# Local attention: dividing a pair of heads by its row sums in one VectorE instruction of 768 columns instead of four

**Profiler page.** How to read it: one execution, slowest core, us unless ns; L and a number is a source line. 1 busy time by engine, 2 the same in 40 slices (tenths; PEclk the granted TensorE clock), 3 DMA queues, 4 the chain that set the end, 5 groups by cost and what they waited for, 6 DMA issues and landing times.

```text
span 3530.7 us, 58337 instructions
## 1 busy us (share of the span) xinstructions
PE 3456.5 (98%) x20452; PEld 2423.6 (69%) x20452; DVE 2573.7 (73%) x7101; ACT 2312.5 (65%) x5077; POOL 742.2 (21%) x882
## 2 busy tenths in 40 slices
PE   7899999999999999999999999999999999999997
PEld 4566776767776667777667777667767667767665
DVE  4577777777777777777777777777777777777764
ACT  2466766766766766766766766766666766666764
POOL 2221222121222122222112222112222212222111
PEclk8899999999999999999999999999999999999999
DMA  5210111111111101111101111101111101111000
GB/s 170 34 24 15 19 31 31 31 25 17 21 31 31 31 21 18 25 31 31 31 21 18 25 31 31 31 21 18 25 31 31 31 17 18 29 31 25 7 7 10
DMA packets 99201, 99.56 MB, mean 28 GB/s; under 512 B 9568, under 2 KB 97504, under 8 KB 98912
## 3 DMA queue, kind: packets, MB, share of 16 engines
q1 hardware_dynamic: 97552, 93.36, 15.2%
q10 hardware_dynamic: 1360, 2.47, 0.2%
HBM read 36.02 MB, written 8.39 MB: 13 GB/s over the span
## 4 chain that ended last, share of the span: by engine, by line
PE 88%; DVE 6%; ACT 4%; issue 2%; DMA 0%; POOL 0%; SPq 0%; POOLq 0%; ACTq 0%; DVEq 0%
PE ps L1114 14%; PE ps L1009 12%; PE ps L1125 8%; PE ps L1090 6%; PE ps L1023 6%; PE ps L1080 5%; PE ps L1069 5%; PE ps L1058 4%; PE ps L924 4%; PE ps L914 3%; PE ps L897 3%; PE ps L1043 3%; PE ps L868 3%; ACT attn_area L746 3%; PE ps L860 2%; PE ps L949 2%
## 5 line engine op out<-in xcount | busy, mean ns | idle before, releaser
L625 POOL TENSOR_TENSOR inv<-ssq_f,minus_half 128x16 f32<-128x16 f32 x128 | 419.4, 3276 | 1057.2 <-DVE ssq_f L1320 1057.1
L746 ACT ACTIVATE attn_area<-attn_area,f_nb,inv 128x128 f32<-128x128 f32 (+1 forms) x1024 | 546.1, 536 | 117.4 <-DVE f_nb L1348 116.6
L1114 PE MATMUL ps<-feed_area,w_s 128*128 128x256 f32 x2560 | 606.1, 382 | 4.2 <-DVE feed_area L1383 3.7
L1114 PEld LDWEIGHTS ps<-feed_area,w_s 128*128 128x128 f32 x2560 | 467.4, 190 | 88.0 <-issue 25.4
L1257 DVE TENSOR_REDUCE c_mx<-ps 128x2 f32<-128x512 f32 x512 | 348.7, 687 | 134.5 <-PE ps L897 132.5
L699 ACT ACTIVATE cond_area<-ps 128x512 f32<-128x512 f32 x512 | 298.9, 592 | 62.4 <-PE ps L914 59.1
L1344 DVE CUSTOM_DVE_ANT_0 attn_area<-ps,cst 128x128 f32<-128x128 f32 (+1 forms) x1024 | 303.4, 351 | 43.3 <-issue 41.2
L1394 DVE SCALAR_TENSOR_TENSOR feed_area<-ps,b_s,feed_area 128x256 f32<-128x256 f32 (+1 forms) x448 | 213.7, 477 | 138.8 <-ACT feed_area L772 123.0
L1125 PE MATMUL ps<-feed_area,w_s 128*128 128x256 f32 x1280 | 293.9, 381 | 0.3 <-DVE feed_area L1394 0.3
L1359 DVE TENSOR_SCALAR attn_area<-attn_area,f_inv 128x128 f32<-128x128 f32 (+1 forms) x1024 | 258.0, 315 | 9.1
L470 DVE COPY attn_area<-ps 128x384 f32<-128x384 f32 x256 | 141.8, 554 | 165.5 <-PE ps L1069 165.4
(11 more groups left out here) (144 smaller groups left out, 6516.0 us busy)
## 6 DMA issues: line engine op xcount, KB each, us to landing
cond_area<-cond_area SPq DMA_DIRECT2D x384, 128.0 KB, 4.6
res_rows<-in_x SPq DMA_DIRECT2D x32, 256.0 KB, 2.7
out<-res_rows SPq DMA_DIRECT2D x32, 256.0 KB, 2.1
x_rows<-in_x SPq DMA_DIRECT2D x31, 256.0 KB, 2.7
f_rows<-in_side SPq DMA_DIRECT2D x31, 256.0 KB, 3.0
wqkv_s<-in_wqkv SPq DMA_DIRECT2D x2, 1536.0 KB, 9.7
cond_area<-cond_area SPq DMA_DIRECT2D x128, 6.0 KB
w_s<-in_w SPq DMA_DIRECT2D x2, 768.0 KB, 12.3
```

Of the source, the lines that this page charges most:

```text
L625: nc.gpsimd.tensor_tensor(inv[:, l, t, :], ssq_f[:, l, t, :], minus_half[:, :], ALU.pow).then_inc(SL[l]["inv_norm"], 1)
L746: nc.scalar.activation(soft[:, h % SOFT, lo:hi], soft[:, h % SOFT, lo:hi], ACT.Exp, bias=f_nb[:, l, q, h:h + 1], scale=inv[:, l, q, h:h + ...
L1114: last = mm(ps[:, N0 + f % 2, c * N:(c + 1) * N], w1_s[:, l, k, lo:lo + P], hn[:, k, :], start=(k == 0), stop=(k == KD - 1))
```

**Starting point.**

| | before |
|---|---|
| time, median of 3 runs | 3531.86 us (3531.86 to 3533.28) |
| span of the profiled execution | 3530.7 us |
| TensorE (PE) busy | 3456.5 us, 98% |
| VectorE (DVE) busy | 2573.7 us, 73% |
| ScalarE (ACT) busy | 2312.5 us, 65% |
| GpSimd (POOL) busy | 742.2 us, 21% |
| chain that ended last | PE 88%, DVE 6%, ACT 4%, issue 2% |
| TensorE's waits for L1359 (the division) | 16.9 us in 37 waits, the longest 1.6 us |

**Computes.**

```python
sim = jnp.einsum('bhwid,bhwjd->bhwij', bq, bk)
mask = (i < j) | (i > j + WINDOW) | (j == -1)
sim = jnp.where(mask, -jnp.finfo(sim.dtype).max, sim)
attn = jax.nn.softmax(sim, axis=-1)
out = jnp.einsum('bhwij,bhwjd->bhwid', attn, bv)
```

**Change tried.** The row sums and their reciprocals are laid out by head and then by window. The reciprocal of a pair writes each value twice, so that a head has four columns (first window twice, second window twice). Columns 1 to 3 of these stand for the three blocks of 128 probabilities of a head, and one multiplication of two operands over 2 heads x 3 blocks x 128 columns replaces four multiplications by a column. The semaphore `probs_scaled` then counts pairs instead of heads and windows, and the transposes of either head wait for the whole pair.

```diff
-    inv_sum=HP, probs_scaled=FH * 2, p_turned=FH, ...
+    inv_sum=HP, probs_scaled=HP, p_turned=FH, ...
...
-        f_sum = sb("f_sum", [P, DEPTH, TILES, FH])
-        f_inv = sb("f_inv", [P, DEPTH, TILES, FH])
+        f_sum = sb("f_sum", [P, DEPTH, FH, TILES])
+        f_inv = sb("f_inv", [P, DEPTH, FH, 2 * TILES])
...
-                                                 accum_out=f_sum[:, l, q, h:h + 1]).then_inc(SL[l]["probs"], 1)
+                                                 accum_out=f_sum[:, l, h, q:q + 1]).then_inc(SL[l]["probs"], 1)
...
-                    pe.wait_ge(SL[l]["probs_scaled"], upto(seq, "probs_scaled", 2 * h + 2))
+                    pe.wait_ge(SL[l]["probs_scaled"], upto(seq, "probs_scaled", h // 2 + 1))
...
-                    V.reciprocal(f_inv[:, l, :, 2 * p:2 * p + 2], f_sum[:, l, :, 2 * p:2 * p + 2]).then_inc(SL[l]["inv_sum"], 1)
+                    V.reciprocal(f_inv[:, l, 2 * p:2 * p + 2, :].rearrange("p h (q a) -> p h q a", a=2),
+                                 f_sum[:, l, 2 * p:2 * p + 2, :].rearrange("p h (q a) -> p h q a", a=1)
+                                 .broadcast_to([P, 2, TILES, 2])).then_inc(SL[l]["inv_sum"], 1)
                     dve.wait_ge(SL[l]["inv_sum"], upto(seq, "inv_sum", p + 1))
-                    for h in (2 * p, 2 * p + 1):
-                        for q in range(TILES):
-                            lo, hi = (0, P) if q == 0 else (P, 3 * P)
-                            V.tensor_scalar(soft[:, h % SOFT, lo:hi], soft[:, h % SOFT, lo:hi],
-                                            f_inv[:, l, q, h:h + 1], None, ALU.mult).then_inc(SL[l]["probs_scaled"], 1)
+                    both = soft[:, (2 * p) % SOFT:(2 * p) % SOFT + 2, :].rearrange("p h (c k) -> p h c k", c=3)
+                    V.tensor_tensor(both, both, f_inv[:, l, 2 * p:2 * p + 2, 1:4].rearrange("p h (c a) -> p h c a", a=1)
+                                    .broadcast_to([P, 2, 3, P]), ALU.mult).then_inc(SL[l]["probs_scaled"], 1)
```

More of the change, by code:

```diff
@@ L250 @@
     scored=2 * QUADS, third_scored=QUADS, masked=FH * 2, neg_max=HP, probs=FH * 2,
-    inv_sum=HP, probs_scaled=FH * 2, p_turned=FH, p_copied_act=len(ACT_TURNS), p_copied_dve=FH - len(ACT_TURNS),
+    inv_sum=HP, probs_scaled=HP, p_turned=FH, p_copied_act=len(ACT_TURNS), p_copied_dve=FH - len(ACT_TURNS),
     pv=FH, o_copied=QUADS, wo_out=KD, x_attn=1,
```

**Predicted.** TensorE, busy 98% of the span, was taken to bound the kernel. Delays of 0.97 us in each of 29 steady passes gave 28 us, counted at three quarters, 21 us, taking 3533 us to 3553 us, range 3539 to 3564.

**Effect.** New time over old: 1.0099, so slower.

| | before | after |
|---|---|---|
| time, median | 3531.94 us (3531.86 to 3533.28, 4 runs) | 3567.85 us (3566.11 to 3570.11, 4 runs) |
| ratio, 95% interval | | 1.0099 (1.0084 to 1.0113) |
| span of the profiled execution | 3530.7 us | 3564.3 us |
| VectorE busy, instructions | 2573.7 us, 7101 | 2574.6 us, 6333 |
| TensorE busy | 3456.5 us | 3464.5 us |

The kernel became 1% slower. The profiled execution after is the fastest of the four; between the two profiled executions 33.6 us are to be explained.

What follows compares the result with a forecast made beforehand.

Steps and rivals of the forecast that it cites:

- VectorE gains almost nothing: On VectorE's division: one new instruction of about 0.96 us replaces four overlapping ones taking 1.01 us together.
- The first head is released 0.41 us later: At TensorE's transposes: the first head waits for the whole multiplication, 0.96 us instead of about 0.55; second head unchanged.
- The pair that held TensorE up already: Pair at 1756.50, transposes 0.13 us behind the second instruction: they would start 0.41 us later.
- the two with little slack: Pairs at 1705.88 and 1793.61: TensorE released 0.39 and 0.17 us after its earlier start.
- The other five pairs: Five of eight pairs in the pass read leave TensorE enough slack, so the later release costs nothing there.
- The delays add up: Each VectorE stretch starts from TensorE's own work, so delays add: 0.97 us in each of 29 steady passes, 28 us.
- the feared alternative: Delays only use up TensorE idle time (74 us) met later anyway; time stays 3533 us; chance within 0.2% was 0.13.
- The discount: Of the 28 us over 29 passes only three quarters counted, 21 us, as two delays rest on slight slack.

**Why the prediction was right in direction and mechanism, and wrong in size.**

The main cause: TensorE transposes the probabilities of a pair of heads, and it now waits until VectorE has divided the whole pair, so the first head of each pair is released about 0.4 us later. The kernel repeats one order of work for each sequence, and at three of the eight pairs of such a pass TensorE, which bounds the kernel, had less than that in hand. A pass grew from 106.52 to 107.54 us. With the four old instructions kept and only that wait moved to the end of the pair, the kernel took 3573.64 us against 3533.17; with the new form cut into one instruction for each head, which releases each head by itself, it took 3531.88 us. The change itself took 3567.85 against 3531.94.

- **VectorE gains almost nothing: right.** The forecast put the new instruction at 0.96 us; it took 958 ns. Its four predecessors add up to 2 x (283 + 347) = 1260 ns by their rows, but they overlap and take 1.01 us on the timeline. So merging saved 0.05 us for each pair, and the wider reciprocal took 0.02 of that back. VectorE's busy time did not move (2573.7 to 2574.6 us), but it is no measure of so small a saving: with only the wait moved and none of VectorE's instructions changed, it rose to 2581.6 us.
- **Why one instruction of the same columns isn't faster.** From 384 to 768 columns the two-operand form goes from 555 to 958 ns, 1.05 ns a column; the one-operand form by a scalar went from 283 to 347 ns between 128 and 256 columns, 0.50 ns a column. The change gave up the faster rate for fewer starts. The Trainium skill, "VectorE: DVE Perf Modes", section "Why `tensor_tensor` can't do 2×_2P or 4×", says that with a second tensor to read there is no port left to fetch two elements of the first at once; the two slopes agree. The Trainium skill, "VectorE: DVE Perf Modes", section "The TRN2 errata", gives (N + 151) / 0.96 ns for an fp32 addition of two tensors. By it an estimate for this form is 957 ns at 768 columns and 557 at 384; the multiplications measured 958 and 555.
- **The first head is released 0.41 us later: right, but for the reciprocal.** The pair that held TensorE up already was to lose 0.41 us in a pass, the two with little slack 0.39 and 0.17. The trace shows 0.43, 0.42 and 0.20, each 0.02 to 0.03 more. The forecast had the reciprocal grow by a few nanoseconds and put nothing for it into the sum; it grew by 24, from 174 to 198 ns. The other five pairs shift nothing, as forecast: with the new instruction in those five alone the kernel took 3533.72 us, and in the three alone 3565.86.
- **The delays add up: right.** A pass grew by 1.02 us (106.52 to 107.54), about the sum of the three shifts less 0.05. TensorE made almost none of it good: the feared alternative, that the delays would fill waits which TensorE meets later anyway, did not occur. TensorE, once 0.43 us late, stayed so up to the next of the three pairs, and 0.63 us late up to the last. The reason given for it, that each division follows from scores which TensorE itself computed earlier in the pass, so that a late TensorE makes the next division late too, fits this and was not tested by itself.
- **The discount was the step that failed.** The forecast had the sum at 0.97 us x 29 = 28 us and then counted three quarters, 21 us, because two of the delays rested on slack of a tenth or two. Those two came in full, 0.42 and 0.20 us. No row asked for the discount: the order is fixed and the steady passes are alike (26 of 28 took 106.51 to 106.53 us before the change), so slack that is missing in one pass is missing in all. The full 28 us would have given 3560 us; the 29 steady passes lost about 30. So 7 us of the missing 12.5 (from 21 to the 33.6 between the profiled executions) are the discount, and 2 the shifts that came out larger.
- **The two ends were left out.** The remaining 3.6 us lie outside the 29 steady passes: 0.74 us ahead of the fourth sequence and 2.9 us in the tail. Two of the tail's transposes, first before and then after the change:

```profile
3475.80 0.98 PE L1069 MATMUL ps<-cst,attn_area 128*128 128x128 f32 x6 [0.76 <-DVE attn_area L1359]
...
3491.09 0.52 PE L1069 MATMUL ps<-cst,attn_area 128*128 128x128 f32 x3 [0.27 <-DVE attn_area L1359]
```

```profile
3509.53 0.85 PE L1069 MATMUL ps<-cst,attn_area 128*128 128x128 f32 x6 [1.19 <-DVE attn_area L1359]
...
3523.92 0.52 PE L1069 MATMUL ps<-cst,attn_area 128*128 128x128 f32 x3 [0.70 <-DVE attn_area L1359]
```

Each of the two waits grew by 0.43 us, so the tail pays for the later release too. How much of the 3.6 us is the change's stays open, as the two ends differ by such amounts between single executions: with one instruction for each head, where the whole lost nothing, the fourth sequence began 1.8 us later than in the kernel before, and the stretch from the last sequence's start to the end was 1.8 us shorter. The forecast, 3553 us with a range to 3564, thus fell short of 3567.85. The medians lie 35.9 us apart and the profiled executions 33.6; 1.7 us of this difference is that the profiled execution after, 3566.11 us, was the fastest of its four. Why those four spread over 4 us stays open.

**What to carry to other kernels.**

Before merging small instructions of a helper engine, look at who waits for the first of them: the bounding engine is released by the end of the merged one, and the few pairs with less slack than the delay pay the difference in every pass. Read the small instructions' cost from their joint stretch on the timeline and not from the sum of their rows, since they overlap (1.26 us of rows were 1.01 us here). Where the order is fixed and repeats, and the rows show less slack than the delay, count the shortfall on the bounding engine in full, and look at head and tail by themselves.

**What the runs showed that was not expected.**

One instruction for each head cost VectorE more than one for the pair (1.03 us against 0.96) and more busy time in total than before the change (2584.0 against 2573.7 us), and the kernel took 3531.88 us against 3533.17 for the kernel before on the same chip, a ratio of 0.9997 (0.9988 to 1.0007). The 10 us of VectorE's busy time cost nothing that can be measured; delays of 0.2 to 0.4 us at three places of a pass cost 1%.
